# The causal layer's output projection joined to the attention core in one part

## The diff under test

The second part with its banks is gone. The projection's transposed tiles go into the banks `mx[0]` and `mx[1]`, its products into `mx[2]` and `sc[0]`. TensorE takes the transposes of the context tiles 0 and 1 ahead of the last product of the values, the first token tile's projection after it, the transposes of tile 2 and the projection of tile 1 next, and only then `turn_output` of the last group's second half. ScalarE copies the high halves of tiles 0 and 1 ahead of the copy of `po`. VectorE normalises the last half ahead of the first addition to x. The projection's matmuls, copies and additions stay the same in number and form.

```diff
+            xd, yd = mx[0:2], [mx[2], sc[0]]
+            cm = NormSems(sem, "ctx", turned_only=True)
+            y_done, x_done = sem("y_done"), sem("x_done")
...
                     for g in range(KV):
                         group(g, g == 0, g < KV - 1)
+                    next_rstd(m, pool)
...
+                    def turn_context(t):
+                        if t == 0:
+                            pe.wait_ge(mx_read, KV * NMU)
+                        if t % TC == 0:
+                            pe.wait_ge(ctx_done, KV * NCH + t // TC)
+                        transpose_tile(m, pe, cm, xd[t % 2], t, ready=False)
+
+                    def dense(t):
+                        pe.wait_ge(cm.xt_lo, t + 1)
+                        if t == 0:
+                            pe.wait_ge(wd_ready, KT)
+                        if t == 1:
+                            pe.wait_ge(exp_done, KV * NS * QPK + BANKS)
+                        if t >= 2:
+                            pe.wait_ge(x_done, t - 1)
+                        rows = slice(t * P, (t + 1) * P)
+                        product(nc, yd[t % 2][:, :], [(m.xt_hi[:, k, rows], m.xt_lo[:, k, rows], wd_hi[:, k, :],
+                                                       wd_lo[:, k, :]) for k in range(KT)]).then_inc(y_done, 1)
+
                     values(KV - 1, NS - 2)
+                    turn_context(0)
+                    turn_context(1)
                     values(KV - 1, NS - 1)
-                    pe.wait_ge(ctx_done, KV * NCH)
+                    dense(0)
+                    turn_context(2)
+                    dense(1)
                     turn_output(KV - 1, 1)
+                    turn_context(3)
+                    for t in range(2, T):
+                        dense(t)
+                        if t + 2 < T:
+                            turn_context(t + 2)
...
-                    read_output(KV - 1, 1)
+                    for t in range(T):
+                        hi_tile(m, act, cm, xd[t % 2], t)
+                        if t == 1:
+                            read_output(KV - 1, 1)
...
+                    def finish(t):
+                        if t == 0:
+                            dve.wait_ge(x_biased, T)
+                        dve.wait_ge(y_done, t + 1)
+                        nc.vector.tensor_tensor(m.x[:, t, :], yd[t % 2][:, :], m.x[:, t, :], ALU.add).then_inc(x_done, 1)
+                        next_moments(m, dve, x_done, t + 1, t)
+
-                    normalise(KV - 1, 1)
-
-
-        with ExitStack() as ctx:
...
-            with nc.Block() as block:
-                @block.tensor
-                def _(pe):
-                    pe.wait_ge(wd_ready, KT)
-                    for t in range(T + 1):
-                        if t < T:
-                            transpose_tile(m, pe, cm, xp[t % 2], t, ready=False)
-                        if t >= 1:
-                            pe.wait_ge(cm.xt_lo, t)
-                            if t >= 3:
-                                pe.wait_ge(x_done, t - 2)
-                            rows = slice((t - 1) * P, t * P)
-                            product(nc, yp[(t - 1) % 2][:, :], ...).then_inc(y_done, 1)
...
                     for t in range(T + 3):
                         if t < T:
-                            lo_tile(m, dve, cm, xp[t % 2], t)
+                            lo_tile(m, dve, cm, xd[t % 2], t)
+                        if t == 2:
+                            normalise(KV - 1, 1)
                         if 2 <= t < T + 2:
                             finish(t - 2)
                         if t >= 3:
                             next_normal(m, dve, t - 3)
```

More of the change, by code:

```diff
@@ L2177, in _ @@
                             next_normal(m, dve, t - 3)
-                @block.gpsimd
-                def _(pool):
-                    next_rstd(m, pool)
     split.close()
```

## What the kernel has to compute

```python
x = x + _L0_attn_ref(_layernorm(x, axis=-1), L0_attn_w_qkv, ...)     # x: 1024 x 512

qkv = jnp.einsum('bsh,oh->bso', hidden_states, w_qkv) + b_qkv       # 32 query heads, 8 key/value groups, 16 wide
...
probs = jax.nn.softmax(scores, axis=-1)                              # scores masked causally
ctx = jnp.einsum('bhqk,bkhd->bqhd', probs, v).reshape(B, S, HIDDEN)
out = jnp.einsum('bsh,oh->bso', ctx, w_dense) + b_dense
```

## Baseline

| what | us |
|---|---|
| median of 3 runs | 1235.2 (1234.18 to 1237.27) |
| time of the profiled execution | 1230.77 |
| its span in the trace | 1229.0 |
| last product of the values of the core starts | about 656.1 |
| first and last matmul of the output projection start | 661.16, 686.00 |
| last normalised tile of the layer starts on VectorE | 689.26 |
| first transpose of the next MoE layer starts | 690.12 |

### One profiled run, no edit

The page is one execution under the profiler, slowest core; times in us unless marked ns, Lnnn a source line. Parts: engine busy times, 40 slices in busy tenths (PEclk is TensorE's granted clock), DMA queues, the critical chain, the costliest instruction groups (busy, mean ns, idle before and its releaser), DMA issues. The chain is left out here.

```text
span 1229.0 us, 20053 instructions
## 1 busy us (share of the span) xinstructions
PE 1090.6 (89%) x5654; PEld 713.4 (58%) x5655; DVE 905.0 (74%) x1780; ACT 704.6 (57%) x1223; POOL 533.2 (43%) x524
## 2 busy tenths in 40 slices
PE   5979999999297899999998897999999929878598
PEld 4857777777184233333335685777777715466454
DVE  5978888888577888888843687888888855535632
ACT  4158887887243277777773315888788714324152
POOL 4336666665556133332221433666666552130200
PEclk9989999999697699999999898999999968989799
DMA  9377899864817212222000466789965470000001
GB/s 347 135 251 178 236 238 262 208 106 64 221 39 180 34 22 35 47 42 34 9 1 2 176 236 244 183 238 281 270 139 106 65 218 1 0 1 1 0 1 69
DMA packets 61655, 151.14 MB, mean 123 GB/s; under 512 B 11072, under 2 KB 15872, under 8 KB 57088
## 3 DMA queue, kind: packets, MB, share of 16 engines
q1 hardware_dynamic: 38064, 95.77, 23.8%
q0 software_dynamic: 21056, 50.07, 20.9%
q10 hardware_dynamic: 2448, 4.26, 0.9%
HBM read 104.89 MB, written 44.97 MB: 122 GB/s over the span
## 5 line engine op out<-in xcount | busy, mean ns | idle before, releaser
L829 POOL DMA_INDIRECT moe_acc_rows<-xn,moe_token_of x94 | 206.7, 2199 | 147.2 <-ACT xn L934 134.6
L989 DVE TENSOR_TENSOR moe_w_lo<-moe_raw,moe_w_hi 128x1536 fp32r<-128x1536 f32 x92 | 161.8, 1759 | 59.4 <-ACT moe_w_hi L923 59.2
L2063 ACT ACTIVATE causal_prob<-causal_sc 128x512 f32<-128x512 f32 (+3 forms) x384 | 165.6, 492 | 60.8 <-PE causal_sc L1969 58.7
L923 ACT CAST moe_w_hi<-moe_raw 128x1536 fp32r x92 | 135.7, 1475 | 75.9 <-issue 75.0
L853 PE MATMUL moe_gu<-moe_w_hi,xt_hi 128*128 128x512 f32 x282 | 149.5, 530 | 0.6 <-DVE moe_w_lo L989 0.6
L1950 PE MATMUL causal_mx<-ks,causal_qs 96*128 96x512 bf16 (+3 forms) x384 | 130.5, 353 | 11.5 <-PEq L1559 6.4
L1969 PE MATMUL causal_sc<-causal_qs,ks 99*128 99x512 bf16 (+3 forms) x384 | 120.5, 333 | 3.9 <-ACT causal_prob L2063 1.8
L853 PE MATMUL moe_gu<-moe_w_hi,xt_lo 128*128 128x512 f32 x282 | 111.7, 396 | 0.0
L853 PE MATMUL moe_gu<-moe_w_lo,xt_hi 128*128 128x512 f32 x282 | 110.7, 393 | 0.0
L1901 POOL TENSOR_SCALAR_AFFINE_SELECT causal_prob<-causal_prob 128x512 f32<-128x512 f32 x64 | 40.7, 636 | 155.7 <-ACT causal_prob L2063 155.7
L845 PE MATMUL moe_gu<-moe_raw,xn 128*128 x188 | 98.0, 603 | 1.6 <-DVE xn L965 1.6
(11 more groups left out here) (323 smaller groups left out, 2683.3 us busy)
## 6 DMA issues: line engine op xcount, KB each, us to landing
moe_raw<-in_w_gu SPq DMA_DIRECT2D x34, 1024.0 KB, 6.2
moe_raw<-in_w_down SPq DMA_DIRECT2D x34, 512.0 KB, 8.3
causal_qs<-causal_parts SPq DMA_DIRECT2D x48, 128.0 KB, 3.8
moe_acc_rows<-moe_zeros SPq DMA_DIRECT2D x2, 2304.0 KB, 16.8
moe_acc_rows<-x SPq DMA_DIRECT2D x18, 256.0 KB, 2.8
moe_xn_rows<-xn SPq DMA_DIRECT2D x2, 2048.0 KB, 10.3
x<-moe_acc_rows SPq DMA_DIRECT2D x16, 256.0 KB, 6.6
xn<-moe_acc_rows ACTq DMA_DIRECT2D x16, 256.0 KB, 7.3
```

Of the source, the lines that this page charges most:

```text
L829: pool.indirect_dma_start(acc_rows[a], bass.IndirectOffsetOnAxis(ap=token_of[:, b - 3:b - 2].bitcast(U32), axis=0), out_rows[(b - 3) % OUT ...
L923: nc.scalar.copy(w_hi[1 - s][:, :, :], raw[:, bass.ds(at + SPLIT_AT, GU_COLS - SPLIT_AT)].rearrange("p (k n) -> p k n", k=SPLIT)).then_inc ...
L989: nc.vector.tensor_tensor(w_lo[1 - s][:, :, :], raw[:, bass.ds(at + SPLIT_AT, GU_COLS - SPLIT_AT)].rearrange("p (k n) -> p k n", k=SPLIT), ...
L2063: nc.scalar.activation(prob[u % PROBS][:, h, o:CH], sc[(u * QPK + h) % BANKS][:, o:CH], ACT.Exp, scale=SCALE).then_inc(exp_done, 1)
```

## Expected

TensorE bounds the projection at 3.25 us a tile, VectorE just keeping up. Starting 3.0 us earlier, less 1.75 for late turn and wait, leaves 1.25, so about 1.3 off 1235.2: 1233.8 us, within 1231.0 to 1236.6.

## Measured

Change in run time: -0.19%.

| | before | after |
|---|---|---|
| median of 22 runs each, us | 1233.2 (1229.8 to 1237.27) | 1230.67 (1228.88 to 1234.36) |
| profiled execution, us | 1230.77 | 1229.65 |
| its span, us | 1229.0 | 1227.8 |

The ratio is 0.9981, with a 95% interval from 0.9974 to 0.9989: about 2.3 us faster, 1.4 to 3.2. The median before was 1235.2 us over the 3 runs known at the time of the prediction; over 22 runs it is 1233.2.

A forecast was written before the change was run, and what follows sets the result against it.

The forecast's parts named there:

- So about 1.3 us come off 1235.2.: Last values to next layer: first projection 3.0 us earlier, 1.75 us lost to late turn and wait, 1.25 us left.
- the 0.3% that was called likeliest: Whole kernel: time within 0.3% of before, chance 0.86; faster by over 0.3% had 0.09, slower 0.05.
- The chain at the full clock: Last values to next layer: tile 0 starts near 658.2 us, tile 1 near 661.4, tile 2 near 666.4 instead of 667.65.
- The way to slower: Projection: VectorE never makes up late division, tiles wait about 0.5 us, next layer's low-clock start stretches; about 1239.5 us, slower 0.05.
- the tail after the last product is unchanged: End of the projection: after tiles 3 to 7 at 3.25 us each, what follows the last product stays as before.

## Looking back

### Why the prediction was wrong

**Main cause of the measured gain.** The change fills a gap in TensorE's work between the last values and the first projection, and that pays twice. The layer ends 1.4 us earlier after its last values at an unchanged clock (35.1 us to the next layer's start before, 33.7 after). And the gap no longer lets TensorE's granted clock fall from 1.00 to 0.50: with the two layers run six times in one program, the first projection of the kernel before ran at the low level in 2 of 6 passes of one execution and in 5 of 6 of another, at 2.4 to 2.8 us each, and in none of 6 with the change. With matmuls that nobody reads put into the gap of the kernel before, it was none of 6 as well.

**The step that failed: "So about 1.3 us come off 1235.2."** The 1.3 us count the earlier work alone, in an account in which the first projection always runs at the full clock; what the gap costs in clock is put at nothing. In the trace that it was read from the clock did stay up. In the twelve passes profiled later it did not in 7, at 2.55 us on average, which makes an estimate of 7/12 x 2.55 = 1.5 us a pass, if a single pass loses it as often as one of six. An account from the traces is then 1.4 saved, plus 1.5, less 0.7 that the next layer gives back: 2.2 us. Measured were 2.5 us between the medians (1233.2 and 1230.67; 2.3 by the ratio, 1.4 to 3.2), and (4624.5 - 4609.6) / 6 = 2.5 us a pass over six passes (2.8 against the runs of the same session alone). The single pass does not by itself rule out a gain of 1.4 us; the six passes do. The 0.3 us left over cannot be told from the scatter of the layers that nobody touched: from the next layer's routing to the last values, unchanged work took 621.6 to 625.1 us from pass to pass of the six-pass runs.

**The starting point of the same step was off, and by more.** 1235.2 us was the median of three runs; over 22 runs the kernel before takes 1233.2. Of the 3.1 us by which 1230.67 lies under the forecast of 1233.8, 2.0 are this. The other 1.1 are the clock in the gap (1.5) less what the next layer gives back (0.7), and the 0.3 that stays open. The range began at 1231.0, so the measured time fell 0.3 us outside. The change of 0.19% lies within the 0.3% that was called likeliest.

**The chain at the full clock was right.** It had the first projection 3.0 us earlier (3.1 measured), the third tile of tokens held up by the division and the first addition and 1.25 us earlier (1.4 measured), and about as much left at the end of the layer (1.4 measured). That the third tile's wait is what cost most of the rest was tested by one swap on VectorE, the addition ahead of the division: the wait of 1.06 us vanished, the layer ended 1.3 us earlier still, and six passes took 5.1 us less.

**The way to slower** that was named had two parts. That VectorE never makes up the late division, so that each tile waits for its bank, did not come: after the third tile no tile waited. A longer stretch of the low clock at the start of the next layer came, in small: the next layer's first eight transposes took 1.94 us and not 1.18, because the clock had fallen before them and not during them, and its start up to the routing took 19.8 us a pass (mean of six) and not 19.0 to 19.1. That gave back 0.7 us, which the sum ("the tail after the last product is unchanged") did not have. That the clock falls earlier there the traces show; why it does was not tested.

### What to carry to other kernels

A gap in TensorE's work cost here its own length and, in a share of the executions, a projection at half the clock behind it; one profiled execution shows one draw of that, so look at the granted clock behind each gap in several executions, or repeat the layer in one program and count. Moving work into the gap removed both costs here, though the next layer's start gave 0.7 us back. Where a serial chain (here the division) is pushed back by the move, put the small operation that frees a buffer ahead of that chain on its engine. A difference of a few tenths of a per cent needs a base of more than three runs, and six copies of the stretch in one program settled here what 12 runs of one copy could not.

### What the runs showed of the hardware that was not expected

- The granted clock fell to 0.50 although no wait of TensorE in the gap was longer than 1.3 us and the engine did twelve transposes and the last values' matmuls between them. Once low, it stayed low over 8 to 12 matmuls of 0.43 us, about 3.5 to 5.5 us, while the engine worked without a pause. The Trainium skill, on the page "TensorE: Matmul & The Clock Gate", section "What's actually happening", says that the rate is set by how busy the engine has recently been; the filled gap, with 0 of 6 against 7 of 12, agrees.
- The same instructions lost the clock in one pass and kept it in the next: 2 of 6 and 5 of 6 in two executions of one program. The same section of the Trainium skill says that the instant at which the clock rises varies, and with it the number of slow matmuls from run to run of the same kernel. The traces agree, with 8 slow matmuls in one and 10 to 12 in others; here it also varies whether the clock falls in the gap at all.
- The clock in the gap is one part of the spread from execution to execution: the two profiled executions of six passes of the kernel before differ by 7.4 us, and all of it lies where the clock was lost. Six passes of the kernel before spread over 14 us (4617.7 to 4631.7), those of the changed kernel over 3 (4608.6 to 4611.6), those of the kernel with the filled gap over 5.4 and those with the addition ahead of the division over 6.2. The last two kept the clock in all six first projections of their profiled executions, so the loss there is not the whole of the spread.
